# Gathering the relation rows of the last layer by pair of chunk and tile, into constant ring slots

## The edit

The relation rows are gathered once a pair in place of once a chunk: 806 gathers in place of 782. A chunk that lies in two tiles is gathered twice. The ring slot of a pair is then its number modulo 64, a constant of the program, and TensorE's sequencer computes only the tile's columns. GpSimd may run 15 groups ahead of the sums; every group of pairs waits for its own gathers. In `setup`, the indices come from the pairs' records (`rel_pair`) instead of the chunks' (`rel_col`), with the same number of transposes and copies, of which one each moves from the column half of a block to the pair half.

```diff
--- before.py
+++ after.py
@@ -270,11 +270,11 @@
                 step(v.tensor_copy(m.src_pair[:, cols], q[:, 0, :]))
                 step(v.tensor_copy(m.loc_pair[:, cols], q[:, 1, :]))
                 step(v.tensor_copy(m.w_pair[:, cols], q[:, 2, :]))
+                step(v.tensor_copy(m.rel_pair[:, cols], q[:, 3, :]))
                 v.tensor_scalar(m.ev_pair[:, cols], q[:, 2, :], m.beta[:, 0:1], None, ALU.mult).then_inc(taken, 1)
                 dve.wait_ge(turned, 2 * b + 2)
                 step(v.tensor_copy(m.src_col[:, cols], psum[:, 1, 0, :]))
-                step(v.tensor_copy(m.ev_col[:, cols], psum[:, 1, 1, :]))
-                v.tensor_copy(m.rel_col[:, cols], psum[:, 1, 2, :]).then_inc(taken, 1)
+                v.tensor_copy(m.ev_col[:, cols], psum[:, 1, 1, :]).then_inc(taken, 1)
             step(v.tensor_copy(hi_i[:, :], m.src_col[:, :]))
             step(v.tensor_scalar(hi_i[:, :], hi_i[:, :], 7, None, ALU.arith_shift_right))
             step(v.tensor_copy(m.hi_col[:, :], hi_i[:, :]))
@@ -287,14 +287,13 @@
             for b in range(CB):
                 if b:
                     pe.wait_ge(taken, 2 * b - 1)
-                for k in range(3):
+                for k in range(4):
                     last = nc.tensor.transpose(psum[:, 0, k, :], rec_pair[:, b, k * P:(k + 1) * P], m.ident[:, :])
                 last.then_inc(turned, 1)
                 if b:
                     pe.wait_ge(taken, 2 * b)
                 nc.tensor.transpose(psum[:, 1, 0, :], rec[:, b, 0, :], m.ident[:, :])
-                nc.tensor.transpose(psum[:, 1, 1, :], ev[:, b, :], m.ident[:, :])
-                nc.tensor.transpose(psum[:, 1, 2, :], rec[:, b, 3, :], m.ident[:, :]).then_inc(turned, 1)
+                nc.tensor.transpose(psum[:, 1, 1, :], ev[:, b, :], m.ident[:, :]).then_inc(turned, 1)
 
 
 def source_softmax(nc, m):
@@ -1014,8 +1013,6 @@
 def relation_sum(nc, m):
 
     groups = [range(j, min(j + G, NPAIRS)) for j in range(0, NPAIRS, G)]
-    loads = [range(c, min(c + G, NC_)) for c in range(0, NC_, G)]
-    lag = -(-(NT - 1 + G) // G)
     with phase(nc) as (sb, ps, sem, block_):
         ring = sb("ring", [P, SLOTS, D])
         onehot = sb("onehot", [P, U, P])
@@ -1027,12 +1024,12 @@
 
         @block.gpsimd
         def _(pool):
-            for q, cs in enumerate(loads):
+            for q, js in enumerate(groups):
                 if q >= AHEAD:
-                    pool.wait_ge(summed, min(q - AHEAD + lag, len(groups)))
-                for c in cs:
-                    pool.indirect_dma_start(ring[:, c % SLOTS, :], None, m.rel_dram[:, :],
-                                            bass.IndirectOffsetOnAxis(ap=m.rel_col[:, c:c + 1], axis=0)).then_inc(fetched[q % AHEAD], 16)
+                    pool.wait_ge(summed, q - AHEAD + 1)
+                for j in js:
+                    pool.indirect_dma_start(ring[:, j % SLOTS, :], None, m.rel_dram[:, :],
+                                            bass.IndirectOffsetOnAxis(ap=m.rel_pair[:, j:j + 1], axis=0)).then_inc(fetched[q % AHEAD], 16)
 
         @block.vector
         def _(dve):
@@ -1058,14 +1055,11 @@
                 nc.tensor.matmul(total[:, b * 512:(b + 1) * 512], zeros[:, 0:P], zeros[:, :], start=True, stop=False)
             for gi, js in enumerate(groups):
                 word = pe.value_load(m.word_row[0:1, gi + 1:gi + 2])
-                if gi < len(loads):
-                    pe.wait_ge(fetched[gi % AHEAD], 16 * len(loads[gi]) * (gi // AHEAD + 1) if len(loads[gi]) == G else 16 * (G * (gi // AHEAD) + len(loads[gi])))
+                pe.wait_ge(fetched[gi % AHEAD], 16 * (G * (gi // AHEAD) + len(js)))
                 pe.wait_ge(hot, gi + 1)
                 for k, j in enumerate(js):
                     col = tile_times(pe, word, k, D)
-                    slot = pe.snap(((SLOTS + j % SLOTS) * D - col) & ((SLOTS - 1) * D), min_val=0, max_val=(SLOTS - 1) * D)
-                    rows = ring[:, :, :].rearrange("p u f -> p (u f)")[:, at(slot, D)]
-                    last = nc.tensor.matmul(total[:, at(col, D)], onehot[:, j % U, :], rows, start=False, stop=False, skip_group_check=True)
+                    last = nc.tensor.matmul(total[:, at(col, D)], onehot[:, j % U, :], ring[:, j % SLOTS, :], start=False, stop=False, skip_group_check=True)
                 last.then_inc(summed, 1)
             for b in range(7):
                 last = nc.tensor.matmul(total[:, b * 512:(b + 1) * 512], zeros[:, 0:P], zeros[:, :], start=False, stop=True)
@@ -1719,7 +1713,7 @@
         m.x, m.h = sb("x", [P, NT, D]), sb("h", [P, NT, D])
         m.acc, m.acc2 = sb("acc", [P, NT, D]), sb("acc2", [P, NT, GROW3])
         m.dinv, m.cnt_inv, m.deg, m.cnt = (sb(n, [P, NT]) for n in ("dinv", "cnt_inv", "deg", "cnt"))
-        m.rel_col, m.loc_pair = sb("rel_col", [P, NPP], I32), sb("loc_pair", [P, NPP])
+        m.rel_pair, m.loc_pair = sb("rel_pair", [P, NPP], I32), sb("loc_pair", [P, NPP])
         m.word_row = sb("word_row", [1, 1 + NPP // G], I32)
         def dram(name, shape, dt=FP32):
             return nc.dram_tensor(name, shape, dt, kind="Internal").ap()
```

## The program it belongs to

```python
def _L3_gnn_ref(node_feats, src, dst, edge_types, rel_weights, w_lin, b_lin):
    h_rel = jnp.einsum('ni,rih->rnh', node_feats, rel_weights)
    msg = h_rel[edge_types, src]
    msg_sum = jax.ops.segment_sum(msg, dst, num_segments=n)
    cnt = jax.ops.segment_sum(jnp.ones((msg.shape[0], 1), msg.dtype), dst, num_segments=n)
    node_msg = msg_sum / jnp.maximum(cnt, 1.0)
    return jnp.tanh(node_msg + node_feats @ w_lin + b_lin)
```

## The kernel as it stood

| what | us |
|---|---|
| median of 3 runs (lowest, highest) | 7030.08 (7029.58, 7034.1) |
| the profiled execution, its time | 7027.77 |
| the profiled execution, its span | 7026.3 |
| first gather of the last layer starts | 5987.77 |
| last gather of the last layer ends | 6966.68 |
| TensorE's closing matmuls of the sum start | 6987.36 |
| GpSimd, the 782 gathers, busy | 740.9 |
| TensorE, the 806 pairs (1612 matmul instructions), busy | 541.4 |

### Profiler output for the unedited kernel

How to read it: one execution, slowest core, us unless ns; L and a number is a source line. 1 busy time by engine, 2 the same in 40 slices (tenths; PEclk the granted TensorE clock), 3 DMA queues, 4 the chain that set the end, 5 groups by cost and what they waited for, 6 DMA issues and landing times. The chain is left out here.

```text
span 7026.3 us, 70861 instructions
## 1 busy us (share of the span) xinstructions
PE 4938.7 (70%) x18760; PEld 3060.1 (44%) x18760; DVE 4834.2 (69%) x6777; ACT 1574.3 (22%) x2964; POOL 2609.0 (37%) x2433
## 2 busy tenths in 40 slices
PE   2777773278888887987868697786876886555555
PEld 1255552145555555883222287322223442433333
DVE  7699999667777776998989989898992002111112
ACT  0044441033333102223434310343431003000000
POOL 0177777788888871000000000000000000677775
PEclk9999999999999997559989965898998998555555
DMA  2000003343333212541101156110115665111111
GB/s 76 7 9 8 8 9 82 84 139 128 135 128 126 77 44 62 160 145 47 56 33 60 38 165 182 47 56 33 56 47 198 260 244 152 52 53 53 53 53 45
DMA packets 412972, 599.05 MB, mean 85 GB/s; under 512 B 85413, under 2 KB 307011, under 8 KB 402955
## 3 DMA queue, kind: packets, MB, share of 16 engines
q1 hardware_dynamic: 334882, 487.35, 21.3%
q0 software_dynamic: 77808, 107.93, 5.7%
HBM read 454.24 MB, written 140.87 MB: 85 GB/s over the span
## 5 line engine op out<-in xcount | busy, mean ns | idle before, releaser
L1034 POOL DMA_INDIRECT ring<-rel_dram,rel_col x782 | 740.9, 947 | 3550.2 <-SPq L71 3312.2
L945 PE MATMUL total<-to,from 128*128 128x256 f32 x2816 | 860.7, 421 | 231.4 <-issue 138.7
L790 POOL DMA_INDIRECT cells_dram<-rec,place x816 | 831.1, 1018 | 451.2 <-issue 241.8
L1503 PE MATMUL sums<-acc,hw 128*64 128x400 f32 x2144 | 782.0, 511 | 206.0 <-DVE acc L1481 206.0
L1068 PE MATMUL total<-ring,onehot 128*128 x1612 | 541.4, 498 | 452.2 <-DMA ring<-rel_dram,rel_col 451.0
L842 POOL DMA_INDIRECT ring<-l_dram,src_pair x600 | 750.9, 1251 | 182.8 <-issue 181.9
L1045 DVE TENSOR_SCALAR onehot<-iota,loc_pair 128x128 f32<-128x128 f32 x806 | 176.7, 287 | 814.0 <-PE total L1068 814.0
L945 PEld LDWEIGHTS total<-to,from 128*128 128x128 f32 x2816 | 465.3, 195 | 579.5 <-issue 552.5
L1068 PEld LDWEIGHTS total<-ring,onehot 128*128 128x128 f32 x1612 | 402.6, 310 | 591.6 <-issue 529.7
L1503 PEld LDWEIGHTS sums<-acc,hw 128*64 128x64 f32 x2144 | 273.9, 138 | 710.0 <-DVE acc L1481 386.5
L545 PE MATMUL node<-moved,onehot 128*128 128x75 f32 x1584 | 365.8, 426 | 220.8 <-DVE moved L419 220.8
(11 more groups left out here) (384 smaller groups left out, 7996.4 us busy)
## 6 DMA issues: line engine op xcount, KB each, us to landing
strip<-ac_dram SPq DMA_DIRECT2D x75, 1600.0 KB, 6.8
ac_dram<-stage SPq DMA_DIRECT2D x125, 640.0 KB, 3.6
count<-ac_dram SPq DMA_DIRECT2D x100, 800.0 KB, 4.2
h<-ac_dram SPq DMA_DIRECT2D x26, 1600.0 KB, 8.1
acc<-ac_dram SPq DMA_DIRECT2D x24, 1600.0 KB, 8.9
lo_row<-lo_dram SPq DMA_DIRECT2D x102, 256.0 KB, 3.5
rel_dram<-rows SPq DMA_DIRECT2D x25, 1024.0 KB, 5.4
mask_dram<-mask SPq DMA_DIRECT2D x25, 800.0 KB, 4.5
```

The costliest lines, as they stand in the source:

```text
L790: pool.indirect_dma_start(m.cells_dram[:, :], bass.IndirectOffsetOnAxis(ap=m.place[:, j:j + 1], axis=0), m.rec[:, j, :], None, bounds_chec ...
L945: nc.tensor.matmul(spots[:, at(spot), :].rearrange("p o n -> p (o n)"), from_[:, n % 2, u, :], to[:, n % 2, u, :, :].rearrange("p k d -> p ...
L1034: pool.indirect_dma_start(ring[:, c % SLOTS, :], None, m.rel_dram[:, :], bass.IndirectOffsetOnAxis(ap=m.rel_col[:, c:c + 1], axis=0)).then ...
L1503: last = nc.tensor.matmul(psum[base:base + 2 * HC, bank + q, 0:PIECE], hw[:, t, k, :], p[i % 3][:, piece], start=t == 0, stop=t == NT - 1)
```

## Timing with the edit

Change in run time: +0.19%.

| | before | after |
|---|---|---|
| median, us (lowest, highest; 33 runs each) | 7030.08 (7025.15, 7037.75) | 7044.24 (7034.73, 7050.02) |
| ratio after / before, 95% interval | | 1.0019 [1.0013, 1.0024] |
| the profiled execution, its time | 7027.77 | 7049.71 |
| the profiled execution, its span | 7026.3 | 7048.0 |

The kernel is slower by 14.2 us; the interval makes that 9 to 17 us. The profiled execution after the change lies at the slow end of its own runs, 5.5 us above their median, so its span must be taken apart with care.

The account below looks back on a forecast made before the run. GpSimd's back-to-back gathers were taken to bound the last layer. Added gathers +30.0, the removed tail -16.5 and setup +3 gave +16.5 us on 7030.1, so 7046 us, range 7038 to 7052.

Parts of the forecast that it names:

- Each gather costs its 1.25 us, 24 of them 30 us: Last layer, GpSimd: 24 added gathers at 1.252 us each on the path that bounds it, +30.0 us.
- The tail behind the last gather goes, -16.5 us: Last layer's end: only two pairs, some 1.4 us, remain after the last landing instead of 26 in 17.9 us; -16.5 us.
- the stretch behind: From the closing matmuls to the kernel's end: forecast to change by 0 us.
- Setup loses 3 us: Setup's blocks: an extra copy, about 0.3 us, and an uncovered transpose, 0.1 to 0.2; near +3 us over seven blocks.
- The slot arithmetic gives nothing: Last layer, TensorE's sequencer: the dropped slot arithmetic falls into its wait for the ring and gives nothing.
- the tail's 0.69 us a pair: Last layer before the change: TensorE took 17.9 us for 26 pairs after the last landing, 0.69 us a pair.
- The side of the line: Whole kernel: 0.23% more, barely over the 0.2% line between no change and slower; chance of slower 0.57, within 0.38.
- The ways to the other side: Gather gaps 10 ns shorter on 806 gathers, 8 us, giving 7038 us, or setup hiding its three us; within 0.2% 0.38.

## Review

### Why the prediction came close, and what it missed

The main cause of the slowdown is 24 more gathers on the engine that paces the last layer, only partly paid back by a shorter tail. The forecast was 7046 us, +16.5; the measured median is 7044.24 us, +14.2 with 9 to 17 as its interval.

**Each gather costs its 1.25 us, 24 of them 30 us: right.** GpSimd issued 782 gathers back to back in 978.9 us before, and 806 in 1008.3 us after, +29.4. Two runs show that this is a price for each gather and not something that came along with the rest of the change. With the gathers of the last 24 pairs left out of the changed kernel (their messages are then made of old rows) its ratio to the kernel before was 0.9987 instead of 1.0019, 22 us less, and its 782 gathers took 977.9 us, 30.5 us less; 26 pairs behind them gave 8.4 us of this back, and the closing part was 2.2 us shorter; with 24 useless gathers added, 830 in all, the ratio was 1.0060, 29 us more, and they took 1039.6 us. TensorE waited for the rows 573 us in the changed kernel and 601 us with the added ones, while GpSimd waited for nobody. The Trainium skill ("DMA: Bandwidth & Descriptors", section "SWDGE vs HWDGE vs iDMA") says that for a DMA issued from GpSimd software on a core of GpSimd computes the descriptor bytes; the trace agrees in that each gather of 128 rows keeps GpSimd busy for 0.947 us, with 0.30 us ahead of the next.

**The tail behind the last gather goes, -16.5 us: right, -17.3 measured.** Before, a group of pairs waited for the load of chunks with the group's own number, and 26 pairs were still to do when the last rows landed: 20.7 us from the last gather's end to the closing matmuls. After, two pairs were: 3.3 us. The pairs alone, which the forecast was made of, went from 17.9 to 0.8 us; the last two had been put at 1.4. Of the 3.3 us, 2.5 pass between the end of the last gather instruction and the first matmul on its rows. The Trainium skill ("DMA: Bandwidth & Descriptors", section "Anatomy of one DMA — SWDGE (gpsimd) path") gives a DMA that GpSimd issues about 2.0 us fixed plus its bytes at 436 GB/s, by which an estimate for 64 KB is 2.15 us. The trace has somewhat more: a median of 2.5 us from the start of a gather to its landing, and 3.5 us from the start of the last gather to the first matmul on its rows.

What the forecast put at nothing is the stretch behind: the closing matmuls took 8.1 us at a mean granted clock of 0.76, where they had taken 7.3 us at 0.84. That took 0.8 us of the gain back.

**Setup loses 3 us: right, 3.2 measured.** Four transposes stand behind two copies instead of three behind three, and a block's period went from 2.32 to 2.86 us: 0.33 for the extra copy (forecast 0.3) and 0.22 for the fourth transpose (forecast 0.1 to 0.2; the four take 1.12 us, the three took 0.90), to the rounding of the rows. With the relation rows' transpose and copy back in the other half the period was 2.32 us again and the next stage began 2.8 us earlier; the whole time was 3 us lower, inside the intervals.

**"The slot arithmetic gives nothing": right for the stretch that waits for GpSimd, but incomplete.** A group of four pairs went from 2.67 to 2.07 us. In the stretch of the gathers TensorE was busy 108 us less, and its wait for the ring (from 6030 us on) went from 436.5 to 573.4 us, 137 more: these 108 and the 29 by which the gathers took longer. With the slot in a register again, in the changed kernel, the ratio was 1.0025, some 4 us more and inside the intervals. What the prediction did not see is that the arithmetic made up a good part of the old tail. It took the tail's 0.69 us a pair as the price of a pair. With 782 gathers, the same 26 pairs behind them, and constant slots they took 9.9 us, and with register slots 16.5 us. (The kernel before took 17.9 us; by the profile's instruction counts it spends three instructions a pair on the slot, the run with register slots 2.25.) So constant slots were worth some 7 us in the tail, about 5 of them by the arithmetic itself and the rest by a granted clock that rose to 1.00 only with them, as estimated below. In the change as made there is no tail left to take them from: both parts attack the same 18 us, and only one can have them.

**The side of the line.** The prediction gave 0.57 to slower by over 0.2% and 0.38 to within 0.2%. The measured ratio is 1.0019, just inside, with an interval on both sides of 0.2%; the sum was 2 us high, which the timed scatter doesn't resolve. The ways to the other side that it named did not happen: not gathers 10 ns shorter, as their period went from 1.2522 to 1.2514 us, under 1 us in all, and not a setup that hides its 3 us.

Left open: why the profiled execution of the changed kernel had 5.6 us more ahead of the last layer. Six other profiled executions, four with the same setup, did not show it, so no part of the measured slowdown is put down to it.

### What to carry to other kernels

Where one engine issues transfers back to back and everybody else waits, price a change by the number of its instructions, and then look at what stands behind the last one: 24 gathers cost 30 us here and 17 came back from a tail that the old order of waits had left. Before two improvements are added up, ask whether they shorten the same stretch. The pace of an engine inside a stretch where it waits (a group in 2.7 or 2.1 us here, out of 5.0) did not set the time in this kernel, but in the tail it does.

### What the runs showed of the hardware

**The granted clock in the tail stayed low with register slots and rose with constant ones.** In both kernels below TensorE leaves the same rhythm (a group of matmuls, then a wait) and then has 26 pairs to do without a wait for rows. The kernel before, in slices of 3 us:

```profile
6972.00:6975.00 3.00, 2.81 (x10) 2.02 (x9) 0.92 (x5) 0.00 (x0) 0.00 (x0) 0.50 0.00 0
6975.00:6978.00 3.00, 2.92 (x9) 2.04 (x9) 0.92 (x5) 0.00 (x0) 0.00 (x0) 0.50 0.02 5
...
6987.00:6990.00 3.00, 3.00 (x6) 1.58 (x6) 0.00 (x0) 0.00 (x0) 0.00 (x0) 0.51 0.00 0
6990.00:6993.00 3.00, 3.00 (x8) 1.33 (x7) 0.00 (x0) 0.00 (x0) 0.00 (x0) 1.00 0.00 0
```

And the kernel with constant slots and 782 gathers:

```profile
6969.47:6971.47 2.00, 2.00 (x9) 2.00 (x10) 0.44 (x3) 0.00 (x0) 0.00 (x0) 0.50 0.00 0
6971.50:6972.00 0.50, 0.50 (x7) 0.50 (x6) 0.42 (x3) 0.00 (x0) 0.00 (x0) 1.00 0.00 0
6972.00:6975.00 3.00, 2.86 (x20) 2.42 (x18) 1.82 (x9) 0.00 (x0) 0.00 (x0) 1.00 0.00 0
```

With the slots in registers the clock stays at 0.50 (1.2 GHz) through 18 us of pairs (16.5 us with register slots and 782 gathers in the changed kernel) and rises to 1.00 (2.4 GHz) only within the closing matmuls; with constant slots it is at 1.00 from 2.0 us after the pairs begin. Each of these is one profiled execution. In those first 2.00 us the kernel with constant slots does 9 matmul instructions at 0.50, which is 0.44 us a pair; at that pace 26 pairs would have taken some 11.6 us (an estimate from that row). By it about 5 of the 6.6 us between the changed kernel's 26 pairs with register slots (16.5 us) and with constant ones (9.9 us) come from the arithmetic itself, and the rest from the clock that came with it. No run separates the two.

**With the slot in a register the gathers took slightly longer, in two pairs of kernels.** The same 806 gathers took 1012.8 us with the slot in a register against 1008.3 and 1010.0 us without, and 782 of them 981.0 against 977.9 us: 3 to 4.5 us. The kernel before speaks against a simple rule: it has more slot arithmetic still, and its 782 gathers took 978.9 us. VectorE's one-hot matrices, which follow TensorE's groups, fall at another place between the gathers then; whether that is how it happens was not tried.
